# Output and residual of a linear-attention and gated-MLP layer kept feature-major

## What was changed

The host gives the kernel a second copy of the input, `x_turned`, with features ahead of tokens, and turns the kernel's output back. The kernel loads the copy into `xe_all` in eight loads on SyncE, between the loads of `x` and the first store. The copy of `ps_o` to `oT` and its transposes are gone: the add reads `ps_o` and `xe_all`, writes `yT`, and the store writes rows of 512 tokens. TensorE waits for the add before it writes `ps_o` again.

```diff
-def build(nc, x, attn_w, ffn_w, decay, out):
+def build(nc, x, x_turned, attn_w, ffn_w, decay, out):
...
+        xe_all = sb("xe_all", [P, B, T])
...
-        oT = sb("oT", [P, T])
-        y_out = sb("y_out", [P, NB, P])
+        yT = sb("yT", [P, T])
...
+            def load_xe(b):
+                sp.dma_start(xe_all[:, b, :], x_turned[b]).then_inc(xe_loaded, 16)
+
             def store_y(b):
                 sp.wait_ge(y_ready, b + 1)
-                sp.dma_start(out_blocks[b], y_out[:, :, :]).then_inc(y_stored, 16)
+                sp.dma_start(out[b], yT[:]).then_inc(y_stored, 16)
...
             with sp.Fori(1, B) as b:
                 sp.wait_ge(x_loaded, b * 16)
                 load_x(b)
+            load_xe(0)
+            with sp.Fori(1, B) as b:
+                sp.wait_ge(xe_loaded, b * 16)
+                load_xe(b)
             with sp.Fori(0, B - 1) as b:
                 store_y(b)
...
-            def copy_oT(b, parts=1):
-                act.wait_ge(oT_psum_ready, b + 1)
-                for cols in column_parts(parts):
-                    nc.scalar.copy(oT[:, cols], ps_o[:, cols]).then_inc(oT_ready, 1)
...
             def residual(b):
-                dve.wait_ge(out_psum_ready, b + 1)
+                dve.wait_ge(oT_psum_ready, b + 1)
+                dve.wait_ge(xe_loaded, (b + 1) * 16)
                 if not isinstance(b, int) or b > 0:
                     dve.wait_ge(y_stored, b * 16)
-                nc.vector.tensor_tensor(y_out[:], ps_t[:].rearrange("p (n e) -> p n e", e=E),
-                                        x_all[:, bass.ds(b * NB, NB), :], ALU.add).then_inc(y_ready, 1)
+                nc.vector.tensor_tensor(yT[:], ps_o[:], xe_all[:, b, :], ALU.add).then_inc(y_ready, 1)
...
+            dve.wait_ge(oT_psum_ready, B)
+            dve.wait_ge(xe_loaded, B * 16)
+            dve.wait_ge(y_stored, (B - 1) * 16)
+            for cols in column_parts(2):
+                nc.vector.tensor_tensor(yT[:, cols], ps_o[:, cols], xe_all[:, B - 1, cols],
                                         ALU.add).then_inc(y_ready, 1)
...
-            def transpose_out(b):
-                pe.wait_ge(oT_ready, b + 1)
-                for n in range(NB):
-                    last = nc.tensor.transpose(ps_t[:, n * P:(n + 1) * P], oT[:, n * P:(n + 1) * P], identity[:])
-                last.then_inc(out_psum_ready, 1)
...
                     else:
                         gate_up(b, 0)
-                        transpose_out(b - 1)
...
-                    if not first:
-                        pe.wait_ge(y_ready, b)
                     for n in range(LB):
                         mm = nc.tensor.transpose(ps_t[:, n * P:(n + 1) * P], kT[:, n * P:(n + 1) * P], identity[:])
...
                     pe.wait_ge(att_ready, b + 1)
+                    if not first:
+                        pe.wait_ge(y_ready, b)
                     for n in range(NB):
                         nc.tensor.matmul(ps_o[:, n * P:(n + 1) * P], v_tok[:, n], att[:, n], start=(n == 0), stop=False)
...
-                for i, bank in enumerate((ps_t, ps_q)):
-                    pe.wait_ge(oT_ready, B + i)
-                    for n in range(i * NB // 2, (i + 1) * NB // 2):
-                        mm = nc.tensor.transpose(bank[:, n * P:(n + 1) * P], oT[:, n * P:(n + 1) * P], identity[:])
-                    mm.then_inc(out_psum_ready, 1)
```

More of the change, by code:

```diff
@@ L133, in build @@
         x_loaded = sem("x_loaded")
+        xe_loaded = sem("xe_loaded")
         stats_ready = sem("stats_ready")
@@ L164, in build @@
         oT_psum_ready = sem("oT_psum_ready")
-        oT_ready = sem("oT_ready")
-        out_psum_ready = sem("out_psum_ready")
         y_ready = sem("y_ready")
@@ L170, in build @@
         x_blocks = x.rearrange("b (n p) e -> b p n e", p=P)
-        out_blocks = out.rearrange("b (n p) e -> b p n e", p=P)
         def column_parts(parts):
@@ L193, in _ @@
                 load_x(b)
+            load_xe(0)
+            with sp.Fori(1, B) as b:
+                sp.wait_ge(xe_loaded, b * 16)
+                load_xe(b)
             with sp.Fori(0, B - 1) as b:
                 store_y(b)
-            for i in range(2):
-                blocks = slice(i * NB // 2, (i + 1) * NB // 2)
+            for i, cols in enumerate(column_parts(2)):
                 sp.wait_ge(y_ready, B + i)
-                sp.dma_start(out_blocks[B - 1][:, blocks], y_out[:, blocks]).then_inc(y_stored, 16)
+                sp.dma_start(out[B - 1][:, cols], yT[:, cols]).then_inc(y_stored, 16)
             sp.wait_ge(y_stored, 16 * (B + 1))
@@ L309, in sequence @@
                     sigmoid_qk(b + 1)
-                copy_oT(b, parts=2 if last else 1)
             act.wait_ge(norm_consts_ready, 1)
@@ L620 @@
                             ((1.0 - DECAY) * DECAY ** -by_block).T], axis=1).astype(np.float32)
-    arrays = {"x": x, "attn_w": attn_w, "ffn_w": ffn_w, "decay": decay}
+    x_turned = np.ascontiguousarray(x.transpose(0, 2, 1))
+    arrays = {"x": x, "x_turned": x_turned, "attn_w": attn_w, "ffn_w": ffn_w, "decay": decay}
     nc = bacc.Bacc("TRN2", target_bir_lowering=False, num_devices=1)
     args = {k: nc.dram_tensor(f"in_{k}", a.shape, mybir.dt.from_np(a.dtype), kind="ExternalInput").ap() for k, a in arrays.items()}
-    y = nc.dram_tensor("out_y", (B, T, E), F32, kind="ExternalOutput").ap()
+    y = nc.dram_tensor("out_y", (B, E, T), F32, kind="ExternalOutput").ap()
     build(nc, out=y, **args)
     r = run_bass_kernel_spmd(nc, [{f"in_{k}": np.ascontiguousarray(a) for k, a in arrays.items()}], core_ids=[0])
-    return r.results[0]["out_y"]
+    return np.ascontiguousarray(r.results[0]["out_y"].transpose(0, 2, 1))
```

## The computation

```python
xn = layernorm(x)                                    # per token, over 128 features
v = xn @ Wv * (1 - DECAY)
k = sigmoid(xn @ Wk + bk)
q = sigmoid(xn @ Wq + bq)
a = einsum('bntd,bnsd->bnts', q, k) * decays         # in blocks of 128 tokens
y = einsum('bnts,bnsv->bntv', a, v)
kv_blk = einsum('bntd,bntv->bndv', k, v * decays[T_BLK - 1, :, None])
kv = einsum('nm,bmdv->bndv', block_decays, shifted(kv_blk))   # state from earlier blocks
y2 = einsum('bntd,bndv->bntv', q, kv) * decays[:, :1]
attn = (y + y2) @ Wo
ffn = (silu(xn @ (w_gate * SCALE).T) * (xn @ (w_up * SCALE).T)) @ (w_down * SCALE).T
return x + attn + ffn
```

## The kernel as it stood

| | before |
|---|---|
| device time, median of 3 (lowest to highest) | 115.81 us (114.88 to 115.96) |
| span of the profiled execution | 113.0 us |
| TensorE matmuls busy (share) | 97.9 us (87%) |
| VectorE busy | 85.8 us (76%) |
| ScalarE busy | 65.9 us (58%) |
| GpSimd busy | 47.0 us (42%) |
| chain that ended last: VectorE, TensorE, issue, ScalarE | 35%, 31%, 16%, 7% |
| load of `x`, 256 KB, issue to landing | 2.8 us (8 times) |
| store of `out`, 256 KB, issue to landing | 2.3 us (7 times) |
| mean granted TensorE clock | 0.970 |

### One profiled run, no edit

The page is one execution under the profiler, slowest core; times in us unless marked ns, Lnnn a source line. Parts: engine busy times, 40 slices in busy tenths (PEclk is TensorE's granted clock), DMA queues, the critical chain, the costliest instruction groups (busy, mean ns, idle before and its releaser), DMA issues.

```text
span 113.0 us, 2035 instructions
## 1 busy us (share of the span) xinstructions
PE 97.9 (87%) x602; PEld 84.6 (75%) x602; DVE 85.8 (76%) x191; ACT 65.9 (58%) x142; POOL 47.0 (42%) x64
## 2 busy tenths in 40 slices
PE   4909719999989979999899799998997999999870
PEld 4908319998869859988778589987796799889740
DVE  0279656577999797979897979989997598539931
ACT  4248404776568544956665458584856478657620
POOL 2041820329441944088127443591448302950400
PEclk9985997699999999999999999999999999999999
DMA  3973333320020001100030002000200020002003
GB/s 59 347 245 93 93 99 99 93 89 3 9 89 4 0 0 48 45 0 0 0 93 0 0 0 93 0 0 0 93 0 0 0 93 0 0 3 93 6 0 93
DMA packets 9190, 5.59 MB, mean 49 GB/s; under 512 B 352, under 2 KB 8928, under 8 KB 9184
## 3 DMA queue, kind: packets, MB, share of 16 engines
q1 hardware_dynamic: 8896, 4.79, 13.6%
q10 hardware_dynamic: 288, 0.72, 2.2%
HBM read 3.41 MB, written 2.10 MB: 49 GB/s over the span
## 4 chain that ended last, share of the span: by engine, by line
DVE 35%; PE 31%; issue 16%; ACT 7%; DMA 4%; DVEq 3%; POOL 2%; POOLq 1%
DVE silu_g L379 9%; DVE h_lo L388 7%; DVE h L383 7%; ACT h_hi L276 4%; DMA x_all<-in_x 4%; PE ps_v L521 3%; DVE stats L348 3%; DVE xn L362 3%; DVE att L411 3%; PE ps_o L460 2%; PE ps_a L529 2%; DVE mean_var L353 2%; PE ps_t L475 2%; PE ps_g L467 2%; PE ps_o L467 2%
## 5 line engine op out<-in xcount | busy, mean ns | idle before, releaser
L276 ACT CAST h_hi<-h 128x512 fp32r<-128x512 f32 x24 | 15.1, 630 | 10.4 <-DVE h L383 10.4
L226 POOL TENSOR_TENSOR h_lo<-h,h_hi 128x512 fp32r<-128x512 f32 x7 | 9.1, 1296 | 24.0 <-ACT h_hi L276 24.0
L388 DVE TENSOR_TENSOR h_lo<-h,h_hi 128x512 fp32r<-128x512 f32 x17 | 15.1, 891 | 4.9 <-ACT h_hi L276 4.8
L362 DVE TENSOR_SCALAR xn<-x_all,mean_var,rstd 128x128 f32 (+1 forms) x32 | 14.4, 510 | 0.7 <-POOL rstd L218 0.7
L222 POOL TENSOR_TENSOR xT<-xT_hi,xT_lo 128x512 f32<-128x512 f32 x8 | 12.1, 1517 | 3.2 <-DVE xT_lo L367 3.2
L296 ACT ACTIVATE v_tok<-ps_v,decay_t 128x128 f32<-128x128 f32 x32 | 9.1, 368 | 6.9 <-PE ps_v L521 6.9
L460 PE MATMUL ps_o<-h_lo,ffn_hi 128*128 128x512 f32 x24 | 10.8, 452 | 2.3 <-DVE h_lo L388 2.3
L379 DVE SCALAR_TENSOR_TENSOR silu_g<-ps_g,sig_g 128x512 f32<-128x512 f32 x16 | 10.8, 675 | 2.1 <-ACT sig_g L272 2.1
L272 ACT ACTIVATE sig_g<-ps_g 128x512 f32<-128x512 f32 x16 | 9.7, 609 | 4.5 <-PE ps_g L467 4.5
L383 DVE SCALAR_TENSOR_TENSOR h<-ps_u,silu_g 128x512 f32<-128x512 f32 x16 | 11.1, 692 | 0.6
L348 DVE BATCH_NORM_STATS2 stats<-x_all 128x6 f32 (+1 forms) x32 | 6.9, 276 | 5.1 <-DMA x_all<-in_x 5.0
(11 more groups left out here) (91 smaller groups left out, 241.9 us busy)
## 6 DMA issues: line engine op xcount, KB each, us to landing
x_all<-in_x SPq DMA_DIRECT2D x8, 256.0 KB, 2.8
out_y<-y_out SPq DMA_DIRECT2D x7, 256.0 KB, 2.3
ffn_int<-in_ffn_w SPq DMA_DIRECT2D x3, 192.0 KB, 5.3
decay_t<-in_decay ACTq DMA_DIRECT2D x1, 450.0 KB, 5.1
attn_f<-in_attn_w ACTq DMA_DIRECT2D x1, 257.0 KB, 3.5
out_y<-y_out SPq DMA_DIRECT2D x2, 128.0 KB, 1.9
```

Of the source, the lines that this page charges most:

```text
L276: nc.scalar.copy(h_hi[:, c], h[:, c]).then_inc(h_hi_ready, 1)
L362: nc.vector.tensor_scalar(xn[:, n], x_all[:, b * NB + n, :], mean_var[:, n, 0:1], rstd[:, n:n + 1], ALU.subtract, ALU.mult).then_inc(xn_re ...
L388: nc.vector.tensor_tensor(h_lo[:, c], h[:, c], h_hi[:, c].bitcast(F32), ALU.subtract).then_inc(h_lo_ready[c], 1)
```

## Measured

The kernel now needs 2.7% more time.

| | before | after |
|---|---|---|
| device time, median (lowest to highest), 4 runs each | 115.34 us (113.56 to 115.96) | 117.66 us (116.92 to 118.19) |
| ratio to before, 95% interval | | 1.0268 (1.0145 to 1.0392) |
| span of the profiled execution | 113.0 us | 114.9 us |
| TensorE matmuls busy | 97.9 us | 96.1 us |
| VectorE busy | 85.8 us | 85.7 us |

The kernel became slower by 2.7% (the interval reaches from 1.5 to 3.9%), with 4 us less of ScalarE's work and fewer matmuls. 114.6 us was forecast.

A forecast was written before the change was run, and what follows sets the result against it. VectorE was taken to set the pace mid-kernel, about 11.8 us a sequence, and TensorE over the last two sequences. The sum 115.8 - 3.8 + 2.9 = 114.9, less a little for ScalarE, gave 114.6 us, range 112.4 to 116.7.

The forecast's parts named there:

- loads 2.8 us apart: On SyncE, the eight 256 KB loads of the input copy were put at 2.8 us each, estimated from the x loads.
- first store at 43.5 us: On SyncE, store 0 was expected behind all eight loads, issued at 43.5 us instead of 32.07.
- landing 2.3 us later: Store 0 was expected to land 2.3 us after its issue, at 45.8 us.
- a delay of the add by 2.9 us: On VectorE, sequence 1's add, due at 42.93 us, waits for store 0 to free the one buffer: about 2.9 us, once.
- The 0.9 us forecast for the very end: At the end the add starts when the bank is ready, so 108.90 to 109.80 us goes: 0.9 us gained.
- The way to a slower kernel that the forecast named: Loads 3.0 us or more apart, store landing after 47 us, 0.68 us waits becoming other VectorE waits: 117.2 us; slower chance 0.20.
- the 0.68 us wait for transposes in sequence 1, counted as a gain: VectorE's add waited 0.68 us for TensorE's output transposes; counted as gained in sequences 1, 3 and 5, 2.0 us together.
- what the rest won: Gains expected after sequence 1: 0.68 us each in sequences 3 and 5, 0.44 us twice on TensorE, 0.9 us at the end.
- allowance for ScalarE's freed copies: A little allowed for ScalarE's nine freed copies, taking the sum from 114.9 to 114.6 us.
- the size of the gain: Removing eight groups of transposes and ScalarE copies was to save 3.8 us: 2.0 on VectorE, 0.9 on TensorE, 0.9 at the end.
- 0.68 us won in one sequence and nothing in the next: Mid-kernel, 0.68 us was to be won only where VectorE waited for transposes: sequences 1, 3 and 5.
- twice 0.44: Over the last two sequences, where TensorE is the chain, 0.44 us gained per removed group, twice, 0.9 us.

## Looking back

### Why the prediction was wrong

**The main cause.** SyncE runs its program in order, and the change put eight loads of 256 KB, each waiting for the one before, ahead of the first store. The first store was issued at 43.84 us instead of 32.07, and since there is one output buffer, VectorE's residual add of sequence 1 waited 3.92 us until it had landed. With the same loads and stores in another order (store 0 after the third load, store 1 after the sixth) the kernel took 112.61 us instead of 117.66; with a buffer for every sequence and the stores as late as ever, 112.86 us. So the change without this wait gains 2 to 3% against the kernel before, and the wait with its aftermath, 5.1 us between 117.66 and 112.61, takes it back and more.

The Trainium skill says in "DMA: Bandwidth & Descriptors", section "Anatomy of one DMA — SWDGE (gpsimd) path", that any wait for a semaphore happens on the issuing sequencer before the transfer is dispatched. That section is on transfers issued by GpSimd; for SyncE the trace agrees: the store whose data was ready at about 32 us went out at 43.84, when SyncE had issued its last waiting load at 43.01 us.

**What was right.** The forecast named this wait, and its size nearly: loads 2.8 us apart (measured 2.76), first store at 43.5 us (43.84), landing 2.3 us later (2.27), and a delay of the add by 2.9 us (46.26 - 42.93 = 3.33). The 0.9 us forecast for the very end came too: from the end of the last `ps_o` product to the end of the span it was 4.1 us before (108.88 to 113.0) and is 3.1 us after (111.78 to 114.9). The way to a slower kernel that the forecast named was another one: loads 3.0 us or more apart and a store landing after 47 us; it landed at 46.1.

**What was wrong, term by term.** The forecast's sum was -1.2 us; the spans of the two profiled executions differ by +1.9 us. The 3.1 us between them are:

| term | forecast | from the traces | difference |
|---|---|---|---|
| delay of the add of sequence 1 against before | +2.9 | +3.33 | +0.4 |
| the 0.68 us wait for transposes in sequence 1, counted as a gain | -0.68 | 0, the add waits longer than that | +0.7 |
| aftermath, from the add of sequence 1 to that of 2 (13.19 against 11.90 us) | 0 | +1.29 | +1.3 |
| what the rest won, from the add of sequence 2 to the end (55.45 against 58.17 us) | -3.1 | -2.72 | +0.4 |
| allowance for ScalarE's freed copies | -0.3 | none seen | +0.3 |

The largest failed step is the third row: the forecast put the aftermath of the wait at nothing ("about 2.9 us of delay, once") and so treated it as a delay that is paid once and then over. While VectorE waited, TensorE ran out of work for 3.30 us, and from its return at 48.59 us to 52 us the granted clock was 0.50, which is 1.2 GHz, before it was 1.00 again. Products of 512 columns started 0.43 us apart instead of 0.23. That the clock is the cause was tried: with twenty products without use put into the idle time, TensorE idled 0.70 us instead, its products after the wait started 0.23 us apart, and the two adds were 11.38 us apart instead of 13.19, although the wait in that run was even longer (6.16 us). Not all of that 1.8 us is the clock: in the kernel with a buffer for every sequence, without a wait and at the full clock, they were 11.88 us apart (before: 11.90), with VectorE's normalizations as long as in the changed kernel (2.75 and 2.79 us), while with the twenty products these took 1.10 us. So about 1.3 us went with the lower clock, which is the table's third row, and about 0.5 us with VectorE and GpSimd out of step, which the kernel before had too. With twelve such products TensorE was still idle for 3.34 us, because the store was later in that run, and the clock fell as before.

The Trainium skill, "TensorE: Matmul & The Clock Gate", section "Wait — 56ns, not 53.3ns?", gives 426.7 ns between starts of 512-column products at 1.2 GHz and 215.7 ns at 2.4 GHz. The trace agrees with the first (0.43 us); this kernel's are at 0.23 us with the full clock, somewhat above the second.

The second failed step is an error in the sum: a wait that a longer wait covers was counted as won. The delay of the add was measured from 42.93 us, the time at which it started before, and that time already held the 0.68 us of waiting for the transposes. Both may not be taken.

The third failed step is the size of the gain. It was put at 3.8 us and 0.3 for ScalarE, 4.1 together. Without the wait the change was worth 3.2 us (112.61 against 115.85 us, with the first two stores put between the loads) and 2.7 us (113.19, without the loads). In the changed kernel the adds in the loop came 11.37 and 11.38 us apart after the wait, where they had been 11.72 and 11.87. The forecast had 0.68 us won in one sequence and nothing in the next. In the kernel with a buffer for every sequence it was so in kind, with less in the first: 11.29 and 11.87 us, 0.43 won and nothing. In the last two sequences and the end 1.9 us were won (1.26, 0.53 and 0.09 us from add to add and to the end), where 0.68, twice 0.44 and 0.9, 2.5 together, had been forecast. The 0.9 us of the end is not in the 0.09, because the add of sequence 6 now follows its last product after 0.04 us instead of 1.40, and so part of the gain counts before it. The allowance for ScalarE has nothing to show for it: its 8.5 us of waits for `ps_o` went with the copies, and its waits for `ps_g` rose from 4.5 to 16.2 us in total.

**What was not the cause.** The traffic: the kernel without any load of the copy (it adds the token-major input in its place) took 113.19 us, the one with all loads and an undisturbed first store 112.61. The new place of the add: both these kernels have it and are faster than the kernel before. And the kernel before with nothing but the loads put in the same place took 122.66 us, 5.6% more than without them; there TensorE waited 4.74 us for the add as well, since the output was in a bank that it needed at once.

How late the first store is depends on the run: it was issued between 43.84 and 46.51 us in the kernels that have the loads ahead of it, as the eight loads took 19.70 to 21.77 us. The run with 46.51 us had a span of 117.5 us, the one with 43.84 us of 114.9: in these two traces what the store is late by appears in the time, nearly one for one.

### What to carry to other kernels

Where a change adds transfers to an engine's program, look at what stands behind them in that program, and follow the oldest dependency back: a store that is late frees its buffer late, and with one buffer the next add waits for it. A transfer that nobody needs yet goes behind one that somebody waits for, or the buffer gets a second copy; either was enough here. When a forecast contains a wait on the engine that sets the pace, ask how long TensorE idles meanwhile and price its return at the lower clock, and never count as gained a smaller wait that the new one covers.

### What the runs showed of the hardware

TensorE idle for 3.30, 3.34 and 4.74 us in the middle of the kernel went with a granted clock of 0.50: for about 3.4 us from TensorE's return after the first two, and for about 6.8 us with the longest, where the clock fell 1.8 us before the return. The longest also had the longest aftermath: 13.72 us to the next add against 11.90 in the kernel before, where the 3.30 us had 13.19. Idle times of up to 1.3 us in the middle of the kernels left it at 1.00. Products put there only to keep it busy kept the clock at 1.00 through a VectorE wait of 6.16 us.

VectorE and GpSimd slow each other in a way that one sees in the lengths. Beside GpSimd's addition `xT`, four normalizations on VectorE took 2.79 us and otherwise 1.10, and a subtraction `h_lo` took 1.81 us and otherwise 0.69. The addition itself took 1.27 us where it started before the subtraction, and 1.76 us where it started just after it. In the kernel before, the two cases alternate from sequence to sequence (adds 11.72 and 11.90 us apart), and so they do without the loads (11.29 and 11.86) and with a buffer for every sequence. In the kernel with the stores between the loads the adds of sequences 1 to 4 came a steady 11.36 us apart, always with 1.10 and 1.81 us. The Trainium skill ("SBUF — State Buffer", section "SBUF: two separate sides") describes a pair of ports that one of the two engines holds alone for a whole instruction while the other is blocked; the lengths above agree with that. Why one kernel alternates and the other doesn't was not tried.
